# The three-stride attention and the second expert dispatch of a four-layer hybrid kernel, put into one unrolled stage

## What was changed

`scales_phase` and `dispatch_phase` are replaced by one stage, `scales_dispatch_phase`. All its steps are written out, without a loop. Chunk c of the tokens is sorted in step c + 4, beside the attention, and scattered in step c + 5.

- A chunk has three tiles (384 tokens) instead of four: 32 chunks of three and one of two.
- Attention gives up a PSUM bank: queries go to `cen`, and the variance to `vps`, with waits that go with it (`q_done` before `mean`, `ln_done` before `tokens`, `v_done` before `var`). The freed bank, `sorted`, holds the three transposed tiles in its first 384 columns, and logits and ranks in the last 128. So the turn of a chunk, its logits and its ranks wait for the chunk's or the previous chunk's `normed` and `at_done`.
- The factor 1/3 is multiplied into the value weights once; ACT no longer copies the output. DVE adds it with its bias from PSUM to X, and POOL doesn't.
- ACT copies both halves of the values.
- POOL issues two scatters, those of one tile, in each of the first three pairs of a step. `shares` moves from pair 3 to pair 2.
- `choose` is cut in two, `choose` and `count_up`; in the first dispatch both are called one after the other, as before. `totals` is called before `total` in pair 2.
- One expert's weights are split every third step: the high half by ACT at the end of a step (s = 3, 6, ...), the low rest by DVE in pair 0 of the next.

```diff
-CHUNKS = chunk_tiles()
+CHUNKS_D2 = chunks_of([4] * 24 + [2])
+CHUNKS_D3 = chunks_of([3] * 32 + [2])
...
-    def scatter(self, pool, c):
+    def scatter(self, pool, c, tiles=None):
...
-        for i in range(nt):
+        for i in range(nt) if tiles is None else tiles:
...
+def scales_dispatch_phase(nc, sh, weights, kind, e, wsplit, rows_dram):
...
+        cps = ps("cen", [C, 512])
+        ko, sorted_ = ps("ko", [C, 512]), ps("sorted", [C, 512])
...
+        d = Dispatch(nc, sh, d_sb, sem, kind, e, wsplit, rows_dram, CHUNKS_D3, [sorted_], sorted_[:, 3 * C:])
...
+        def steps(body):
+            for s in range(-LEAD, NG + LATE + 3):
+                body(Step(s, s))
+
+        def chunk(s, ahead):
+            c = s.g + ahead
+            return c if 0 <= c < len(d.chunks) else None
...
+            d.centre_gate(pe)
+            pe.wait_ge(wready, 9)
+            pe.wait_ge(zeroed, ZEROED)
...
+            def turn_rows(c):
+
+                if c is None:
+                    return
+                pe.wait_ge(res_done, min(c + 1, NG))
+                if c >= 1:
+                    pe.wait_ge(d.normed, c)
+                d.logits(pe, c, c)
+                d.turn(pe, c)
+
+            def ranks(c):
+
+                if c is None:
+                    return
+                pe.wait_ge(d.normed, c + 1)
+                d.positions(pe, c, c + 1)
+
+            def body(s):
+                for p in range(PAIRS):
+                    turn(*pair(s, p, -9), pair(s, p, 3))
+                    if p == 0:
+                        turn_rows(chunk(s, -4))
+                    scores(*pair(s, p, 3))
+                    if p == 3:
+                        ranks(chunk(s, -4))
+                    if p == 2:
+                        mean(s.ahead(3))
+                    values(*pair(s, p, -10))
+                    if p == 0:
+                        tokens(s.ahead(-1))
+                    if p == 1:
+                        queries(s.ahead(2))
+                        keys(s.ahead(2))
+                    if p == 3:
+                        var(s.ahead(3))
...
+            def residual(at):
+                if not at.exists():
+                    return
+                dve.wait_ge(pv_mm, (at.g + 1) * PAIRS)
+                dve.scalar_tensor_tensor(out=X[:, cols(at.g)], in0=ops_[:, 0:T], scalar=b_use[:, 2:3], in1=X[:, cols(at.g)],
+                                         op0=ALU.add, op1=ALU.add).then_inc(res_done, 1)
+
+            def body(s):
+                c = chunk(s, -4)
+                for p in range(PAIRS):
+                    if p == 2:
+                        residual(s.ahead(-3))
+                    shift(*pair(s, p, 2))
+                    if p == 1 and c is not None:
+                        d.negmean(dve, c)
+                        d.scale(dve, c)
+                    if p == 2:
+                        totals(s.ahead(-1))
+                    total(*pair(s, p, 0))
+                    if p == 0:
+                        norm(s.ahead(2))
+                        if c is not None:
+                            d.stats(dve, c)
+                        if due(s.g - 1) and s.g % 3 == 1 and s.g // 3 <= EXPERTS:
+                            d.split_low(dve, s.g // 3 - 1)
+                    if p == 1:
+                        highest(s)
+                        if c is not None:
+                            d.choose(dve, c)
+                    if p == 2:
+                        if c is not None:
+                            d.count_up(dve, c)
+                    if p == 3:
+                        factors(s.ahead(-1))
+                        if c is not None:
+                            d.weigh(dve, c)
+                            d.place(dve, c)
...
+            def body(s):
+                for p in range(PAIRS):
+                    if p == 1:
+                        position(s.ahead(2))
+                    probs(*pair(s, p, -8))
+                    if p == 1:
+                        parts(s.ahead(-1))
+                    if p == 2:
+                        lower(s)
+                    if p == 2:
+                        shares(s.ahead(-1))
+                    c = chunk(s, -5)
+                    if c is not None and p < d.chunks[c][1]:
+                        d.scatter(pool, c, (p,))
...
+            def body(s):
+                c = chunk(s, -4)
+                for p in range(PAIRS):
+                    if p == 0:
+                        inverse(s.ahead(2))
+                        k_out(s.ahead(1), (3,))
+                    if p == 2:
+                        q_out(s.ahead(2))
+                    expo(*pair(s, p, 1))
+                    if p == 1 and c is not None:
+                        d.rstd(act, c)
+                    turned(*pair(s, p, -9))
+                    if p == 0:
+                        arrange(s.ahead(1))
+                        lowered(s.ahead(-1))
+                    if p == 1:
+                        v_out(s.ahead(-1))
+                        if c is not None:
+                            act.wait_ge(d.scaled, c + 1)
+                            d.norm(act, c)
+                    if p == 2:
+                        square(s.ahead(3))
+                        if c is not None:
+                            d.gate(act, c)
+                        k_out(s.ahead(2), (0,))
+                    if p == 3:
+                        k_out(s.ahead(2), (1, 2))
+                        logvar(s.ahead(3))
+                        if c is not None:
+                            d.names(act, c)
+                        if due(s.g) and s.g % 3 == 0 and s.g // 3 <= EXPERTS:
+                            d.split_high(act, s.g // 3 - 1)
...
-            scales_phase(nc, sh, scales)
-        dispatch_phase(nc, sh, "d3", MOE3, w3, rows_dram)
+            scales_dispatch_phase(nc, sh, scales, "d3", MOE3, w3, rows_dram)
```

More of the change, by code:

```diff
@@ L1153, in _, with __init__, tiles_of @@
             over_steps(act, body, LEAD)
-def scales_phase(nc, sh, weights):
+class Experts:
+    def __init__(self, hidden):
+        self.hidden = hidden
+        self.part = C if hidden % C == 0 else 96
+        self.chunks = hidden // self.part
+        self.half = hidden + self.chunks * C
+        self.bias_at = 2 * self.half
+        self.width = 2 * self.half + self.chunks + 1
+MOE2, MOE3 = Experts(192), Experts(512)
+def tiles_of(c):
+    return range(c * CHUNK, min(TILES, (c + 1) * CHUNK))
@@ L1162, in scales_phase, with sorting_steps @@
+def sorting_steps(quads, groups_done):
+    turns, step = [], 0
+    for c, t0, nt, o in quads:
+        while groups_done(step) * T < (t0 + nt) * C:
+            step += 1
+        turns.append(step)
+        step += 1
+    return turns
+def scales_dispatch_phase(nc, sh, weights, kind, e, wsplit, rows_dram):
     SCALES = 3
@@ L1219, in scales_phase, with _ @@
         block = ctx.enter_context(nc.Block())
+        def steps(body):
[4 more added lines that the diff above has]
+            return c if 0 <= c < len(d.chunks) else None
+        @block.sync
+        def _(sp):
+            d.weights(sp)
+            d.pads(sp)
         def pair(s, p, ahead):
@@ L1368, in body @@
                         var(s.ahead(3))
[L1370 removed]
+            steps(body)
+            d.totals(pe)
         @block.vector
@@ L1662, in v_out @@
                     act.wait_ge(pv_mm, (at.g - 1) * PAIRS)
-                dst, src = v_places(at, 0)
-                act.activation(dst, src, ACT.Copy).then_inc(v_left, 1)
+                for r in range(2):
+                    dst, src = v_places(at, r)
+                    last = act.activation(dst, src, ACT.Copy)
+                last.then_inc(v_done, 1)
             def body(s):
+                c = chunk(s, -4)
                 for p in range(PAIRS):
@@ L2160, in chunks @@
         def chunks(step):
-            return [c for c, q in enumerate(LAST_QUAD) if turns[q] == step]
+            return [c for c, q in enumerate(d.last_quad) if turns[q] == step]
         @block.sync
@@ L2232, in _ @@
                 for c in chunks(s - 2):
-                    d.positions(pe, c, len([k for k in range(len(CHUNKS)) if turns[LAST_QUAD[k]] <= s - 1]))
+                    d.positions(pe, c, len([k for k in range(len(d.chunks)) if turns[d.last_quad[k]] <= s - 1]))
                 if group(s):
@@ L2244, in _ @@
                 for c in chunks(s):
-                    d.logits(pe, c, len([k for k in range(len(CHUNKS)) if turns[LAST_QUAD[k]] <= s - 2]))
+                    d.logits(pe, c, len([k for k in range(len(d.chunks)) if turns[d.last_quad[k]] <= s - 2]))
             d.totals(pe)
@@ L2462, in _ @@
+            for c in range(len(d.chunks)):
                 d.scatter(pool, c)
```

840 lines of the change are left out of this document (367 added, 473 removed).

## What the kernel has to compute

```python
t = t + _L2_attn_ref(_ln_t(t))
t = t + _L2_ffn_ref(_ln_t(t), L2_ffn_Wg, ...)      # 8 experts, top 2
t = t + _L3_attn_ref(_ln_t(t), L3_attn_Wq, ...)    # softmax over keys at strides 1, 2 and 4, averaged
t = t + _L3_ffn_ref(_ln_t(t), L3_ffn_Wr, ...)      # 8 experts, top 2, hidden width 512
```

## The kernel as it stood

| | us |
|---|---|
| median of three runs | 2400.16 (2399.35 to 2404.34) |
| profiled execution | 2404.97 |
| its span, first to last instruction | 2403.2 |
| mean granted TensorE clock | 0.861 of full |

### Its profile

One profiled execution on the slowest core, in us unless ns is written; L12 is line 12 of the kernel. 1 busy time (PEld: TensorE's weight loads), 2 busy tenths in 40 slices (PEclk: granted clock), 3 DMA queues, 4 the chain that ended last, 5 costly groups with the idle time before them and its releaser, 6 DMA issues. The chain is left out here.

```text
span 2403.2 us, 53239 instructions
## 1 busy us (share of the span) xinstructions
PE 1784.2 (74%) x16241; PEld 1241.7 (52%) x16241; DVE 1668.8 (69%) x4819; ACT 1370.0 (57%) x2989; POOL 1428.9 (59%) x1509
## 2 busy tenths in 40 slices
PE   7999997997777527777647888886333159999983
PEld 3555554774555415555433555554322147777763
DVE  5888886884878626656546898884654447888864
ACT  5777774564666325555406898883322147777760
POOL 4565562110577737767763667764777737767765
PEclk9999998998988569998958999995555579999995
DMA  6000000001311146665450000002611347777747
GB/s 118 9 0 0 0 1 1 1 0 41 104 55 55 55 124 182 179 174 161 140 218 1 2 0 0 0 1 57 211 64 54 90 159 232 232 233 225 231 150 321
DMA packets 169793, 233.09 MB, mean 97 GB/s; under 512 B 60032, under 2 KB 131957, under 8 KB 162190
## 3 DMA queue, kind: packets, MB, share of 16 engines
q1 hardware_dynamic: 142446, 172.32, 24.2%
q0 software_dynamic: 26880, 52.27, 6.4%
q10 hardware_dynamic: 288, 6.42, 0.6%
HBM read 155.37 MB, written 79.23 MB: 98 GB/s over the span
## 5 line engine op out<-in xcount | busy, mean ns | idle before, releaser
L2689 POOL DMA_INDIRECT expert_out<-moe_yr,moe_to x448 | 495.8, 1107 | 260.1 <-DVE moe_yr L2668 137.5
L2093 POOL DMA_INDIRECT expert_rows<-d_row,d_pos x392 | 380.6, 971 | 198.9 <-issue 177.5
L2604 ACT ACTIVATE moe_ah<-moe_hps,moe_w 128x512 f32<-128x512 f32 (+1 forms) x336 | 230.1, 685 | 209.4 <-PE moe_hps L2554 207.1
L2645 DVE TENSOR_TENSOR moe_hl<-moe_ah,moe_hh 128x512 fp32r<-128x512 f32 (+1 forms) x336 | 235.5, 701 | 101.1 <-ACT moe_hh L2609 95.2
L1898 ACT ACTIVATE d_row<-d_xt,d_nm,d_drs 128x128 f32<-128x128 f32 x196 | 73.8, 456 | 181.6 <-DMA expert_rows<-d_row,d_pos 179.0
L550 POOL TENSOR_TENSOR window_pr<-window_pr,window_rc 113x392 f32<-113x392 f32 x128 | 108.9, 851 | 106.5 <-DVE window_rc L494 106.4
L2552 PE MATMUL moe_hps<-moe_xh,moe_w 128*128 128x512 f32 (+1 forms) x336 | 139.0, 414 | 37.6 <-DMA moe_w<-moe_split 28.6
L1839 PE MATMUL d_small<-d_wgc,X 128*128 128x8 f32 x392 | 74.7, 318 | 113.3 <-DVE d_at L2035 113.3
L2540 PE MATMUL moe_xps<-ident,moe_xb 128*128 128x128 f32 x448 | 73.4, 289 | 113.1 <-DMA moe_xb<-expert_rows 113.0
L2564 PE MATMUL moe_yps<-moe_hh,moe_w 128*128 128x512 f32 (+1 forms) x336 | 144.5, 430 | 0.9 <-DVE moe_hl L2645 0.9
L538 POOL TENSOR_TENSOR window_sc<-window_sc,window_mx 113x392 f32<-113x392 f32 x128 | 107.8, 842 | 50.4 <-DVE window_mx L468 49.5
(11 more groups left out here) (270 smaller groups left out, 5185.2 us busy)
## 6 DMA issues: line engine op xcount, KB each, us to landing
moe_w<-moe_split SPq DMA_DIRECT2D x56, 1026.5 KB, 5.2
moe_xb<-expert_rows SPq DMA_DIRECT2D x112, 264.0 KB, 3.0
moe_w<-moe_split SPq DMA_DIRECT2D x56, 449.5 KB, 3.5
c_yy<-expert_out SPq DMA_DIRECT2D x28, 448.0 KB, 6.5
final_yy<-expert_out SPq DMA_DIRECT2D x28, 448.0 KB, 7.0
expert_out<-moe_yr,moe_to POOLq DMA_INDIRECT x448
X<-in_x SPq DMA_DIRECT2D x32, 196.0 KB
expert_rows<-d_row,d_pos POOLq DMA_INDIRECT x392, 2.3
```

The source lines that it names most:

```text
L2093: pool.indirect_dma_start(out=self.rows_dram, out_offset=bass.IndirectOffsetOnAxis(ap=self.pos[j][:, i, k:k + 1], axis=0), in_=self.row[j] ...
L2604: act.activation(ah[n % NH][0:P, :], hps[n % 3][0:P, :], func, bias=bias(b, k)[0:P]).then_inc(h_done, 1)
L2645: dve.tensor_tensor(hl[n % NH][0:P, :], ah[n % NH][0:P, :], hh[n % NH][0:P, :].bitcast(F32), ALU.subtract).then_inc(hl_done, 1)
L2689: pool.indirect_dma_start(out=y_dram, out_offset=bass.IndirectOffsetOnAxis(ap=to[j][:, t:t + 1], axis=0), in_=yr[j][:, t, :], in_offset=No ...
```

## Measured

New time over old: 0.9855, so faster.

The changed kernel takes 2369.8 us (median of four runs, 2356.2 to 2371.4), the kernel before 2401.1 (median of four): ratio 0.9855, 95% interval 0.9823 to 0.9887, that is 27 to 43 us faster. Forecast was 2342, with a range of 2300 to 2388. So the direction was right, and the gain, 31 us, about half of the 58.6 us that were worked out. The profiled execution took 2371.35 (span 2369.5).

The account below looks back on a forecast made before the run. Attention was held bound by nearly full DVE, ACT and PE, the dispatch by POOL's descriptors. Start 2.2, 28 steps of 17.0, low halves 9.6 and the tail ended at 1880.9, not 1939.5: 58.6 us saved, 2342 forecast, range 2300 to 2388.

Parts of the forecast that it names:

- Start: Start of the merged stage: PE waits for the dispatch's constants, costing 2.2 us with all engines queued behind.
- DVE's chunk, 4.8, and the moved V copy and residual: DVE per full step: sorting three tiles adds 4.8 us, the V copy leaving saves 0.72, the residual adds 0.65.
- DVE's step, 15.2 + 0.45 + 0.35 + 0.7: Full step: 15.2 us of DVE, plus waits at normalisation (0.45), at statistics (0.35) and for PE's clock (0.7).
- The eight low halves: DVE's splitting of the expert weights: 1.20 us each, 9.6 for the stage at most, at least 0.
- The rule weighed: Skill page: GpSimd and VectorE lock each other out, delaying scatter descriptors; a scatter near 5 us, the step beyond 30.
- POOL, 14.4 + 0.25: POOL per full step: 14.4 us of work fits under DVE's 16.0; entering scatters adds 0.25, upper bound 2.8.
- rival 1: Full steps: POOL becomes the bound through entries to scatters, step 18.0 us, 28 us later, 2370; chance 0.20.
- The clock, 0.85 and 0.7: PE in full steps: granted clock 0.85, making DVE wait 0.7 us per step, bounds 0 and 2.4.
- End: Stage's tail: full steps end at 1810.6, last placing at 1858.4, next stage 22.5 us later at 1880.9.
- Rivals 3: Full steps: scatters stretch to 1.91 us beside a full DVE, 109 us more, 2451; chance 0.03.
- 4 (half clock throughout): Full steps: PE stays at 1.2 GHz, step 20.8 us, 2448; chance 0.03.
- 5 (each chunk's chain in full): Full steps: no overlap, each chunk's 8.1 us chain stands in the step, 19.4 us, 2409; chance 0.05.

Follow-up runs that it names:

- e2: Changed kernel with DVE weighing the sorting chunk ahead of the factors instead of behind them: 2364.9 us.
- e4: Changed kernel with the weight halvings early, weighing before the factors and the negated mean behind the maxima, all three together: 2359.6 us.
- e12: Changed kernel with denominator and maximum as reductions, negated mean later, second weight's column from ACT, mean product doubled, low halves before statistics: 2357.2 us.
- e3: Changed kernel with the negated mean moved behind the maxima of the scores: 2357.0 us.
- e11: e10 with PE also making the product of the mean twice in each step: 2337.1 us.
- e10: Changed kernel with later statistics, gate passes and transposes behind the scores, denominator as an earlier sum, second weight's column from ACT: 2339.9 us.

## Review

### Why the prediction was right or wrong

**Start.** 2.2 us were priced. The attention's first product came 6.9 after the stage's start (forecast 6.6), the third factors 3.35 later than before, while the stage itself began 3.4 later (1256.4 for 1253.0). The delay was gone by then: 0.

**DVE's chunk, 4.8, and the moved V copy and residual.** Somewhat too high. The rows of the chunk's operations sum to 165.8 us in the window, 6.9 a step, but neighbouring operations overlap and are counted twice in such a sum (all of DVE's rows sum to 444.9 us, where it was busy 399.9). Counted once, the chunk takes 6.2 a step, and 4.0 without the hold-ups on `d_den`, `d_nm` and `d_pick`. The attention's own operations take 9.6, where 11.26 - 1.26 - 0.72 + 0.65 = 9.9 were priced.

**DVE's step, 15.2 + 0.45 + 0.35 + 0.7.** This is the step that failed: it put the hold-ups of DVE behind POOL's tensor operations at nothing. Measured are 399.93 / 440 x 18.31 = 16.64 busy and 1.67 idle; the sum had 17.34 with the low halves' share, of it 15.1 busy and 2.25 idle. The hold-ups are 1.29 (`d_den`) + 0.69 (`d_nm`) + 0.25 (`d_pick`) + 0.10 (`scales_top`, 470 before) + 8 x 1.89 / 28 = 0.54 (low halves) = 2.9; the rest of DVE's work was 1.3 less than priced and the waits 0.6 less: 2.9 - 1.3 - 0.6 = 1.0 a step, 28 us. So it is partly luck that the total stayed inside the range: terms priced 1.9 too high hid two thirds of one that was left out. The waits named were there: statistics 18.6 / 24 = 0.8 with PE (0.35 and a part of the clock's 0.7), normalisation 0.1 (0.45).

**The eight low halves, "1.20 each, at most".** Wrong: 3.1. In each of their seven steps in the window `scales_top` is held as well (1.46 or 1.47 us, 0.20 in the other 17 steps). The bound from above came from a row of a stage in which POOL ran no tensor operation, and such a row bounds nothing from above here.

**The rule weighed.** It was read in one direction, scatters held by DVE, and priced as a rival there. The scatters hardly changed (962 ns median for 958; seven took 1.81 us). What cost the time was the other direction, POOL's tensor operations holding DVE, and no row of the dispatch could show it. The attention's rows could: `scales_top`, a maximum over 32 numbers, took 470 ns there, its reduction over 128 took 275.

**POOL, 14.4 + 0.25; rival 1.** POOL was busy 313.05 / 440 x 18.31 = 13.0 and had 5 us of waits and issue a step. A scatter behind a tensor operation had 0.15 to 0.17 of idle time and took 1.01, where the pair's second had 0.30 and 0.96: the 0.25 was nil, the bound of 2.8 far off.

**The clock, 0.85 and 0.7.** It was 0.80. It could not be read off from a busy share, since the clock of the window moved between 0.77 and 0.83 with the order and form of operations, and to 0.85 to 0.88 with the doubled product.

**End.** The tail from the last full step to the last placing took 1887.4 - 1838.9 = 48.5 (47.8 forecast), from there to the next stage 19.0 (22.5), with the pads late next, as said. Against the stage's own start the end is 22 us late: 27.2 - 2.2 + 0.7 - 3.5. The stage began 3.4 later, and the profiled execution is 25 us above the 2346.4 worked out for it.

**Rivals.** By its number the outcome is rival 1's 2370, but not by its mechanism, since POOL had 5 us to spare in a step. Rivals 3 (scatters stretch), 4 (half clock throughout) and 5 (each chunk's chain in full) did not happen, nor did 2.

**Open.** The full steps without a low half come in lengths of about 16.6 and 18.0, and the granted clock nearly tells them apart. Of the changed kernel's eighteen (the last two of the 28 left out, in which the attention runs out), the eight with at most 3.8 us at 1.2 GHz took 16.6 to 17.1, the ten with 6.6 to 11.5 us took 17.0 to 18.3. DVE's own work is alike in both; the 1.4 us more are in some a longer hold-up (`d_nm` 2.05 us instead of 0.89), in others waits for PE (the statistics 1.49 instead of 0.52, then the residual). So a hold-up and a wait fill the same time there, which is theory C's view. It does not show which comes first, since a longer step also gives PE more idle time. And the clock is not the only cause: with the weighing moved, e2 and e4 have steps of 16.5 to 16.7 with 5.0 to 8.3 us at 1.2 GHz, and e12 has steps of 18.6 with 5.0.

### What to carry to other kernels

When two pipelines are merged, ask of each short DVE operation that touches SBUF twice which tensor operation of POOL will now run beside it, and price it at what is left of that one (here 0.2 to 2.1 us), or write it as a reduction. Such a hold-up is counted as busy time, so look at the mean duration of the smallest operations before trusting a busy share. Moving one such operation passes the hold-up to the next of its kind (e2, e3), and in a version with a new wait on the other engine one came back larger (e12): count the net over all of them, and the waits that come in their place.

### What was not expected of the hardware

- An addition on 128 x 3 numbers took 1453 ns in the mean beside POOL's products and 166 without; as a sum along a row, in the same place, 150.
- The hold-up ends with POOL's work and not with one instruction: beside two products without a gap it lasted 1.52 us, beside a gapless run of three (position, product, parts) 2.08. `scales_top` was held for 1.47 us up to 0.08 behind the end of a product that started only 0.47 after it (seven times in the window); what held it before that start, while POOL was in a scatter, is not shown.
- A doubled matmul cost nothing: 20.3 us more of them in 440 left PE's busy time at 342.9 for 342.2, since the granted clock rose from 0.80 to 0.85 (in e11 to 0.88, from 0.80 in e10).
